# Patch loads of an attention loop issued by ScalarE instead of SyncE

## The diff under test

The loads of xa and xb leave SP's slot and become a function that ScalarE calls in its own slot, behind the high parts of image i+2. They wait for the same semaphores as before and go out on ScalarE's own DMA queue. The transposes, the stores and all other loads stay with SP.

```diff
 # SP
             def slot(i):
-                if valid(i + 7, NB):
-
-                    eng.wait_ge(toka_done, i + 4)
-                    eng.dma_start(xa_sb[:, (i + 3) % 4], xa[i + 7]).then_inc(ld_xa[(i + 3) % 4], 16)
-                p = -(-(i + 3) // 2) if i < 0 else (i + 3) // 2
-                if (i == -3 or i == -2 or i > 0 and i % 2) and valid(p + 2, NP):
-
-                    eng.wait_ge(tokb_done, p + 1)
-                    eng.dma_start(xb_sb[:, p % 2], xb[p + 2]).then_inc(ld_xb[p % 2], 16)
                 turn(i + 2)
 # ScalarE
+            def load_patches(i):
+                if valid(i + 7, NB):
+
+                    eng.wait_ge(toka_done, i + 4)
+                    eng.dma_start(xa_sb[:, (i + 3) % 4], xa[i + 7]).then_inc(ld_xa[(i + 3) % 4], 16)
+                p = -(-(i + 3) // 2) if i < 0 else (i + 3) // 2
+                if (i == -3 or i == -2 or i > 0 and i % 2) and valid(p + 2, NP):
+
+                    eng.wait_ge(tokb_done, p + 1)
+                    eng.dma_start(xb_sb[:, p % 2], xb[p + 2]).then_inc(ld_xb[p % 2], 16)
+
...
                 high_parts(i + 2)
+                load_patches(i)
                 if i in mid_slot:
```

## The program it belongs to

```
h = concatenate([patches @ W.T + b, txt], axis=1)          # (32, 273, 192), patches (32, 196, 768)
z = layernorm(h)
s = where(causal, z @ z.T / sqrt(192), -1e9)
h = h + softmax(s) @ z
z = layernorm(h)
patch_out = gelu(z[:, 6:] @ fc1_w.T + fc1_b) @ fc2_w.T + fc2_b
cls_out   = weight * chosen route of 5 small networks on z[:, :6]
h = h + concatenate([cls_out, patch_out], axis=1)
```

## The kernel as it stood

| | |
|---|---|
| time of the profiled execution, its span | 446.7 us, 444.9 us |
| TensorE busy | 421.8 us (95%) |
| VectorE, ScalarE, GpSimd busy | 296.0, 249.1, 176.3 us |
| TensorE busy in 46 to 66, 66 to 86, 86 to 121 us | 17.18 of 20, 19.05 of 20, 33.00 of 35 us |
| TensorE busy in 121 to 158, 158 to 190 us | 37.00 of 37, 28.03 of 32 us |
| mean busy share of the 16 DMA engines in 24 to 158 us | 0.93 to 1.13 by stretch |
| granted TensorE clock over the span | 0.985 of full |
| xa loads, xb loads: number, median from issue to landing | 32, 4.6 us; 16, 4.9 us |

### Profiler output for the unedited kernel

How to read it: one execution, slowest core, us unless ns; L and a number is a source line. 1 busy time by engine, 2 the same in 40 slices (tenths; PEclk the granted TensorE clock), 3 DMA queues, 4 the chain that set the end, 5 groups by cost and what they waited for, 6 DMA issues and landing times.

```text
span 444.9 us, 9923 instructions
## 1 busy us (share of the span) xinstructions
PE 421.8 (95%) x3691; PEld 349.5 (79%) x3691; DVE 296.0 (67%) x861; ACT 249.1 (56%) x498; POOL 176.3 (40%) x287
## 2 busy tenths in 40 slices
PE   7988979989999999797999999999999999999997
PEld 6877979889999989663777786886977666777776
DVE  0666967888888877624688374575568777776553
ACT  1245434556565535429767367567377766666662
POOL 2345444456664675700054231431423344444100
PEclk9999999999999999988999699999999999999999
DMA  7999699799899995215158303404302232321111
GB/s 221 286 242 273 139 234 170 197 228 230 176 223 204 226 218 103 56 29 135 47 116 137 71 1 73 65 23 57 73 1 72 71 72 72 85 66 48 39 56 57
DMA packets 80108, 54.42 MB, mean 122 GB/s; under 512 B 64221, under 2 KB 70214, under 8 KB 79965
## 3 DMA queue, kind: packets, MB, share of 16 engines
q1 hardware_dynamic: 80061, 53.80, 55.9%
HBM read 30.66 MB, written 7.94 MB: 87 GB/s over the span
## 4 chain that ended last, share of the span: by engine, by line
PE 79%; DMA 7%; SPq 5%; DVE 3%; issue 2%; POOL 2%; ACT 2%; DVEq 0%; ACTq 0%; POOLq 0%
PE bank L544 13%; PE bank L769 8%; PE bank L771 8%; PE bank L770 8%; DMA xt<-v 6%; PE bank L745 5%; PE bank L747 5%; PE bank L746 5%; PE bank L748 5%; PE bank L749 5%; SPq L416 3%; PE bank L827 2%; PE bank L602 2%; PE bank L810 2%; PE bank L808 2%
## 5 line engine op out<-in xcount | busy, mean ns | idle before, releaser
L1397 DVE SCALAR_TENSOR_TENSOR glo<-g,up,ghi 128x512 f16<-128x512 f32 (+2 forms) x108 | 82.2, 767 | 70.5 <-ACT ghi L958 70.3
L949 ACT ACTIVATE g<-bank,b_sb,down 128x512 f32<-128x512 f32 (+2 forms) x108 | 81.1, 754 | 46.0 <-PE bank L749 46.0
L769 PE MATMUL bank<-w2hi,ghi 128*128 128x192 f16 (+2 forms) x414 | 101.9, 246 | 0.0
L770 PE MATMUL bank<-w2lo,ghi 128*128 128x192 f16 (+2 forms) x414 | 101.8, 246 | 0.0
L771 PE MATMUL bank<-w2hi,glo 128*128 128x192 f16 (+2 forms) x414 | 101.8, 246 | 0.0
L958 ACT ACTIVATE ghi<-g,up 128x512 f16<-128x512 f32 (+2 forms) x108 | 75.0, 700 | 0.0
L544 PE MATMUL bank<-wtok_sb,xa_sb 128*128 128x192 f32 x384 | 69.2, 330 | 1.0 <-DMA xa_sb<-in_xa 1.0
L544 PEld LDWEIGHTS bank<-wtok_sb,xa_sb 128*128 128x128 f32 x384 | 61.8, 190 | 1.3 <-DMA xa_sb<-in_xa 1.3
L1099 POOL TENSOR_TENSOR v<-x,v 128x512 f16<-128x512 f32 (+2 forms) x18 | 20.5, 1139 | 93.5 <-ACT v L922 93.4
L745 PE MATMUL bank<-xt,w1hi 128*128 128x512 f16 (+2 forms) x108 | 40.7, 378 | 2.5 <-ACT g L949 2.5
L770 PEld LDWEIGHTS bank<-w2lo,ghi 128*128 128x128 f16 (+2 forms) x414 | 41.5, 100 | 1.9
(11 more groups left out here) (193 smaller groups left out, 933.2 us busy)
## 6 DMA issues: line engine op xcount, KB each, us to landing
xa_sb<-in_xa SPq DMA_DIRECT2D x32, 384.0 KB, 4.6
xb_sb<-in_xb SPq DMA_DIRECT2D x16, 384.0 KB, 4.9
out_ab<-h SPq DMA_DIRECT2D x15, 384.0 KB
aout_sb<-in_aout SPq DMA_DIRECT2D x5, 576.0 KB, 4.9
ain_sb<-in_ain SPq DMA_DIRECT2D x5, 288.0 KB, 3.7
xt<-v SPq DMA_TRANSPOSE x82, 4.2
h<-in_txtb SPq DMA_DIRECT2D x2, 450.0 KB, 5.7
ain_sb<-in_ain SPq DMA_DIRECT2D x1, 864.0 KB, 6.3
```

What stands on the lines that cost most here:

```text
L769: eng.matmul(out, hi, w2hi[:, q, :], start=(q == 0), stop=False)
L770: eng.matmul(out, hi, w2lo[:, q, :], start=False, stop=False)
L949: eng.activation(g32[:, u % 4, 0:N], ps_f1[u % 4][:, 0:N], ACT.Gelu, bias=b1_sb[:, q:q + 1], scale=down[:, 0:1]).then_inc(gelu_done, 1)
L1397: eng.scalar_tensor_tensor(glo[:, s % 2, q, 0:N], g32[:, u % 4, 0:N], up[:, 3:4], ghi[:, s % 2, q, 0:N], ALU.mult, ALU.subtract).then_inc( ...
```

## Expected

TensorE was taken to bound the attention loop; shortening seven xt waits by 0.3 to 0.6 us each gives about 2 to 4 us; 442.7 minus 2.2 gives 440.5 us, 8 times in 10 between 436.5 and 444.5.

## On the chip

Run time went up by 3.1%.

| | before | after |
|---|---|---|
| time, median (lowest to highest) | 442.85 us (442.38 to 447.38, 4 runs) | 458.35 us (453.85 to 459.68, 4 runs) |
| ratio, 95% interval | | 1.0308 [1.0211, 1.0406] |
| span of the profiled execution | 444.9 us | 456.5 us |
| granted TensorE clock over the span | 0.985 | 0.970 |

Some executions of every kernel ran some per cent longer than the others; the ratios here leave them out and the medians do not, and the profile of the last experiment is of such an execution (450.23 us, beside a median of 442.16).

A forecast was written before the change was run, and what follows sets the result against it.

The forecast's parts named there:

- What bounds the loop: Attention loop: TensorE sets the time; DMA changes can only give transfer-ended idle time, 11.7 us in seven waits for xt.
- On two queues the transposes need not wait for the patch loads: SP's queue in the loop: xt no longer behind 384 KB patch loads, saving 0.5 to 1 us per transposed pair.
- 10.6 at worst: Landing of xt transfers: 2.4 us at best, 4.2 in the median, 10.6 at worst.
- The rival that the prediction did name: Load packets interleave with transposes, xt lands about 1 us later, waits grow by half: 447 us; slower in all 0.23.
- ScalarE pays nothing: ScalarE's slot: 48 load issues of 0.34 us fall in idle time, behind high_parts and ahead of a waiting copy.
- Issues and waits off SP's stream, so that transposes start some tenths of a microsecond earlier: SP's slot: without 0.34 and 0.33 us of issue and token-product waits, transposes start some tenths of a microsecond earlier.

The follow-up runs named there:

- the last experiment: Against the changed kernel, all patch loads back on SP's queue, but behind the transposes of image i+2: 442.16 us, ratio 0.9944 to the kernel before.

## Looking back

### Why the prediction was wrong

**What was measured, and its main cause.** 458.35 us against 442.85, ratio 1.0308 [1.0211, 1.0406]; 440.5 us had been forecast. The cause is that the patch loads run on a second DMA queue beside the transposes, not the order of the transfers and not ScalarE's work. With the patch loads behind the transposes as in the change, but all on SP's queue, the kernel took 442.16 us, ratio 0.9944 [0.9905, 0.9983]. With the loads on the second queue as in the change and only the large text load cut into smaller ones, ScalarE's work unchanged, it took 450.89 us. On two queues some transposes land late where much other load is under way: the two transposes of image 0 land 9.85 us after the first issue instead of 4.80, those of image 7 10.46 instead of 6.31, and TensorE waits for them 7.27 and 6.96 us instead of 2.22 and 2.82. In six kernels with loads on a second queue every one had at least one such pair over 8 us, 16 pairs in all, in one trace of each; in the two kernels with one queue there was none in 64 pairs. The two traces hold 11.6 of the 15.5 us between the medians, as the profiled execution before was 3.9 us over its median; that rest is not traced.

**What bounds the loop: right.** TensorE sets the time, and the idle time that a transfer ends is that of the score products waiting for xt, 11.7 us in all before. The change acted there and, but for 0.8 us that was lost before the first of the moved loads went out, nowhere else: from image 8 to image 31 the distance to the kernel before stays at 11.1 to 12.5 us, and the feed-forward part is as long as it was (248.3 us from the last image's exponents to the end, in both traces).

**"On two queues the transposes need not wait for the patch loads": the step that failed.** It counted 0.5 to 1 us saved per pair of an image's transposes. Over 32 images the mean from the first issue of a pair to its last landing went from 5.03 to 5.42 us instead. The Trainium skill ("DMA: Bandwidth & Descriptors", section "Issuing engines are not separate DMA queues") says that DMAs started by different engines run on the same 16 DMA engines and interleave, and that starting them from several engines saves only issue time. The trace agrees on the interleaving: from 63 to 65 us, with text on one queue and patches on the other, the packets that ended were 247 KB of text and 369 KB of patches, side by side, where on one queue the text went first (897 KB of it and 90 KB of patches from 54 to 60 us). The issue time was saved as well, as told below, but 3% of the kernel's time were lost with it. Giving the transposes a queue with no load in front of them, by moving every load of the loop to the other queue, made it worse (459.57 us, longest pair 13.34 us).

**The median hid the price.** The prediction read the landing times by minimum and median (2.4 and 4.2 us), and these did not move at all; its "10.6 at worst" was no transpose of the loop but one of the 18 of the feed-forward part that the same row counts. In the loop the longest took 6.6 us before and 9.2 after. The cost is in a few transposes. A small delay is covered (in the kernel before, the rows of images 4 to 6 land 1.4 to 2.0 us before the scores start); one of 4 to 5 us stops TensorE, and of the 12.5 us of distance at most 1.4 come back by image 31.

**The rival that the prediction did name** (packets interleave, xt lands about 1 us later, the waits grow by half, 447 us) had the right sign and was too small, and the chance of 0.23 for slower was too low. By its own terms it comes to 448.5 us, as half of 11.7 is 5.9. But the landings did not all move by 1 us: the mean pair grew by 0.4 us, and two pairs by 4 to 5. The waits grew by 8.3 us, from 11.7 to 20.0, and it had no term for the clock: the clock falls within each idle stretch of about 7 us, and TensorE works at the lower level for 4.5 and 2.9 us after them (granted 0.84 and 0.83 in two windows of about 20 us that had 1.00 before), which gives 3.8 us more of busy time for the same 3691 matmuls. Together that is 12.1 us, close to the 11.6 us between the spans.

**ScalarE pays nothing: right, as far as the runs show.** It issues 42 loads, not the 48 that were counted (six stay with SP ahead of the loop), and 27 of them from slot i = 7 on, where the distance to the kernel before grows no further. With only the large text load split and ScalarE's work unchanged, the loss at image 7 was gone.

**Issues and waits off SP's stream, so that transposes start some tenths of a microsecond earlier: right.** From the last low part of an image to the issue of its first transpose it was 0.40 us in the mean of 32 images before and 0.08 after. The slower landings took it away: from the low part to the landing of the pair it was 5.43 us before and 5.50 after. The transposes ahead of the patch loads on one queue gave 0.56% by the ratio and 0.2% by the medians. That this is near the 0.5% forecast for the change is luck, as in the one trace of that kernel, of an execution of 450.23 us, the transposes start no earlier (0.47 us) and the waits for xt are no shorter (12.0 us).

**What stays open.** Which of the pairs becomes late depends on where the loads fall: with the first five moved loads back on SP (453.18 us) it was image 1 instead of image 0, beside image 7; with patch loads held back until the transposes of one image had landed it was images 1, 3, 13 and 17 (456.78 us). The kernel with only these five loads on ScalarE (452.09 us) lost 3 us more at images 7 and 8 without a late pair, at a wait of 2.98 us in which the clock fell; why the clock fell there and not at the 2.82 us of before was not tried. Every run that moved loads to a second queue also changed the moment at which they go out; no run separates the two further. How the DMA engines come to hold up a transpose is only argued, below.

### What to carry to other kernels

Here a transfer that must land on time was not sped up by moving the bulk loads to another queue: the packets of both queues ran side by side, and the order that one queue had kept was lost. First try the order on one queue: the urgent transfer ahead, the bulk behind it (here 442.16 us, where the second queue had 458.35). Where a wait is ended by a transfer, look at the longest landings at the places that TensorE waits for, not at the median, and see that the row counts those transfers alone. Add the time at the lower clock that a long wait brings with it.

### What the runs showed of the hardware

Packets of a transpose are held and let go together. In the packet records after the change 14 packets that engines had begun between 26.43 and 26.59 us, among them the 256-byte packets of transposes, all ended between 28.80 and 28.83 us, 2.24 to 2.38 us each; two begun at 67.18 us ended at 70.48 and 70.49, with 18 others, begun from 69.63 to 70.11, at 70.46 to 70.51. It happens on one queue as well (two begun at 61.01 us ended with twelve others of over 0.6 us at 63.05 to 63.09 before the change). It looks as if an engine that reaches the transpose early waits for the others; that is not shown.

While such a pair is under way on two queues the load packets get slow as well. A 3 KB packet of the patches usually takes 0.12 us; beside the pair of image 0, 53 load packets took over 0.3 us, 44.9 us together, where the same pair on one queue had 8, with 3.8 us. From 22 to 25 us all engines together moved 0.25 MB; the kernel before moved 0.40 MB from 21 to 24 us. That two queues set the engines further apart, so that more of them stand and wait, would explain both, and the late transposes; it is argued from these records, and no run took it by itself.

TensorE's clock fell near shorter waits than 7 us too: in the trace of the kernel with the new order on one queue it fell at 66.84 us, 0.94 us after a wait of 1.95 us had ended, and before the change at 189.53 us, 1.15 us after one of 2.86 us, while after the one of 2.82 us that ended at 64.37 us it stayed up.
